# A graph kernel with its first gather in the setup, sums scattered by 512 edges, a reordered first hop and narrower last node blocks

## What was changed

In `setup`, the index loads come first, `src` before `dst`; the weights of the last layer and the split bias leave for `first_hop`; the eight gathers of group 0 are issued there, and the block does not wait for them. In `edge_softmax` the fills of `none_rows` and `zeros` are made by VectorE behind the first normalisation, the sums are copied out of PSUM and scattered by halves, and each unit issues two gathers and two scatters. In `first_hop` the scan and the means of the group before come ahead of a group's normalisation. In `hop_and_nodes` 23 blocks of 4096 nodes are followed by five with 16, 8, 8, 8 and 8 rows in each partition, and a block's result is stored one block later.

```diff
+LEAD = 23
+BLOCKS = [(m * P * NK, P, NK) for m in range(LEAD)]
+for parts, k in ((P, NK // 2), (P, NK // 4), (P, NK // 4), (106, NK // 4), (106, NK // 4)):
+    BLOCKS.append((BLOCKS[-1][0] + BLOCKS[-1][1] * BLOCKS[-1][2], parts, k))
+NT = len(BLOCKS)
...
# setup, GpSimd
-                pool.wait_ge(filled, 6)
-                for to, frm in layer_weights(range(1, G)):
-                    pool.dma_start(to, frm).then_inc(m_loaded, 16)
-                pool.wait_ge(m_loaded, 16 * 5 * (G - 1))
+                pool.wait_ge(v_out, 1)
+                pool.sem_inc(pool_gate, 1)
+                for k in range(T):
+                    pool.indirect_dma_start(x_all[:, k, :], None, x, bass.IndirectOffsetOnAxis(ap=src_t[:, k:k + 1], axis=0)) \
+                        .then_inc(x_full[0], 16)
...
# setup, ScalarE
+                act.wait_ge(s_loaded, 16 * 2)
+                act.dma_start(dstn[0:1, 1:CHUNK + 2], dst[0:CHUNK + 1].rearrange("(c e) -> c e", c=1)).then_inc(d_loaded, 16)
+                act.dma_start(dstn[1:full, :], bass.AP(dst.tensor, CHUNK - 1, [[CHUNK, full - 1], [1, CHUNK + 2]])).then_inc(d_loaded, 16)
...
# edge_softmax, GpSimd
-                        if t == 0:
-                            pool.wait_ge(f_copied, i + 1)
+                        if t % J == 0:
+                            pool.wait_ge(f_copied, Q * i + t // J + 1)
...
-                gather(0, range(T))
-                nc.gpsimd.memset(none_rows[:, :, 0:F], 0.0).then_inc(none_set, 1)
+                gather(1, range(T))
...
-                nc.gpsimd.memset(zeros[:, :], 0.0).then_inc(zeros_set, 1)
-                for i in range(1, AHEAD):
+                for i in range(2, AHEAD):
                     gather(i, range(T))
-                gathers = (range(0, 5), range(5, 6), range(6, 7), range(7, 8))
-                scatters = (range(0, 0), range(0, 3), range(3, 6), range(6, 8))
+                gathers = (range(0, 2), range(2, 4), range(4, 6), range(6, 8))
+                scatters = {3: (1, range(0, 2)), 0: (2, range(2, 4)), 1: (2, range(4, 6)), 2: (2, range(6, 8))}
...
# edge_softmax, ScalarE
                     if u == 0 and 0 <= i - 2 < NI:
-                        copy_f(i - 2)
+                        copy_f(i - 2, 1)
+                    if u == 2 and 0 <= i - 1 < NI:
+                        copy_f(i - 1, 0)
...
# edge_softmax, VectorE
                     norm(0, name)
+                nc.vector.memset(none_rows[:, :, 0:F], 0.0).then_inc(none_set, 1)
+                nc.vector.memset(zeros[:, :], 0.0).then_inc(zeros_set, 1)
...
# first_hop, VectorE
                 for i in range(NI + 1):
+                    if i == 4:
+                        split_b2()
+                    if i >= 1:
+                        scan(i - 1)
+                        means(i - 1)
                     if i < NI:
                         norm(i)
-                    if i >= 1:
-                        scan(i - 1)
-                    if i < NI:
                         layernorm_out(nc, dve, ls, i + 1, stage_all[:, tiles_of(i), 0:F], cc[:, :, :], rs[:, :])
-                    if i >= 1:
-                        means(i - 1)
...
# hop_and_nodes, SyncE
                     if m + S - 1 < NT:
                         load_nodes(m + S - 1)
                     load_edges(m)
-                    if m >= 1:
-                        store(m - 1)
+                    if m >= 2:
+                        store(m - 2)
+                store(NT - 2)
                 store(NT - 1)
```

More of the change, by code:

```diff
@@ L32 @@
 NK = 32
-NT = -(-N // (P * NK))
+LEAD = 23
[3 more added lines that the diff above has]
+NT = len(BLOCKS)
+assert BLOCKS[-1][0] + BLOCKS[-1][1] * BLOCKS[-1][2] == N
 XW = F + 1
@@ L75, in gnn_program @@
         gate, pool_gate = sem("gate"), sem("pool_gate")
-        m_loaded = sem("m_loaded")
         ident = sb("ident", [P, P])
@@ L89, in gnn_program @@
         x_all = sb("x_all", [P, NTL, F])
-        setup(nc, m_loaded, src, dst, keep_d, mask_d, a_tab, w_msg, b_msg, w_attn, b_attn, w1l, b1, w1r, w2l, b2, w2r,
-              ident, ones3, wts, out_sum, w1, b1c, epsc, w2g, w2n, b2r, src_t, row_t)
-        edge_softmax(nc, gate, pool_gate, x, efeat, mask_d, f_tab, ag_tab, ident, epsc, wts, out_sum, src_t, row_t, x_all)
+        x_full = [sem(f"x_full{k}") for k in range(RING)]
+        setup(nc, pool_gate, x, src, dst, keep_d, mask_d, a_tab, w_msg, b_msg, w_attn, b_attn,
+              ident, wts, out_sum, epsc, src_t, row_t, x_all, x_full)
+        edge_softmax(nc, gate, pool_gate, x, efeat, mask_d, f_tab, ag_tab, ident, epsc, wts, out_sum, src_t, row_t, x_all, x_full)
         with ExitStack() as hops:
@@ L102, in gnn_program, with setup @@
             need = hsb("need", [1, NT], i32)
-            first_hop(nc, gate, pool_gate, dst, f_tab, a_tab, keep_d, ident, epsc, src_t, need, x_all, g_all, stage_all, ag_all, rc_all)
+            first_hop(nc, gate, pool_gate, dst, w1l, b1, w1r, w2l, b2, w2r, ones3, w1, b1c, w2g, w2n, b2r, f_tab, a_tab, keep_d, ident, epsc, src_t, need, x_all, g_all, stage_all, ag_all, rc_all)
             hop_and_nodes(nc, gate, pool_gate, x, f_tab, a_tab, ag_tab, keep_d, out, ident, epsc, ones3, w1, b1c, w2g, w2n, b2r,
                           row_t, need, x_all, g_all, stage_all, ag_all, rc_all)
-def setup(nc, m_loaded, src, dst, keep_d, mask_d, a_tab, w_msg, b_msg, w_attn, b_attn, w1l, b1, w1r, w2l, b2, w2r,
-          ident, ones3, wts, out_sum, w1, b1c, epsc, w2g, w2n, b2r, src_t, row_t):
+def setup(nc, pool_gate, x, src, dst, keep_d, mask_d, a_tab, w_msg, b_msg, w_attn, b_attn,
+          ident, wts, out_sum, epsc, src_t, row_t, x_all, x_full):
     full = E // CHUNK
@@ L139, in setup @@
             sem(n) for n in ("v_keep", "v_end", "v_off", "v_offn", "v_prod", "v_row", "v_srcf", "v_mask", "v_sel", "turned", "v_out"))
-        v_b2, v_b2left, b2_loaded, l_loaded = (sem(n) for n in ("v_b2", "v_b2left", "b2_loaded", "l_loaded"))
         stored, stacked = sem("setup_stored"), sem("stacked")
[L143 to L152, removed]
         with nc.Block() as block:
@@ L155, in _ @@
             def _(sp):
[L156 to L161, removed]
+                sp.wait_ge(filled, 1)
+                sp.dma_start(srcn[0:full, :], src[0:full * CHUNK].rearrange("(c e) -> c e", e=CHUNK)).then_inc(s_loaded, 16)
+                sp.dma_start(srcn[full:NC, 0:rest], src[full * CHUNK:E].rearrange("(c e) -> c e", c=1)).then_inc(s_loaded, 16)
+                sp.wait_ge(filled, 3)
+                sp.dma_start(wts[0:F, :], w_attn).then_inc(w_loaded, 16)
+                sp.dma_start(wts[F:EK, :], b_attn.rearrange("(o c) -> o c", o=1)).then_inc(w_loaded, 16)
+                sp.dma_start(wts[M0:M0 + F, :], w_msg).then_inc(w_loaded, 16)
+                sp.dma_start(wts[M0 + F:M0 + EK, :], b_msg.rearrange("(o c) -> o c", o=1)).then_inc(w_loaded, 16)
+                sp.wait_ge(v_sel, 2)
+                sp.dma_start(wts[H0:SK, :], sel[:, :]).then_inc(stacked, 16)
+                sp.wait_ge(filled, 4)
                 sp.dma_start(a_tab[EP:EP + P, :], zrow[:, :]).then_inc(stored, 16)
@@ L166, in _ @@
                 sp.dma_start(keep_d.rearrange("o (c e) -> (o c) e", e=CHUNK), keep[:, :]).then_inc(stored, 16)
+                sp.wait_ge(w_loaded, 16 * 4)
+                sp.wait_ge(stacked, 16)
                 sp.wait_ge(stored, 16 * 3)
@@ L171, in _ @@
                 act.wait_ge(filled, 2)
[L172 to L190, removed]
+                act.wait_ge(s_loaded, 16 * 2)
+                act.dma_start(dstn[0:1, 1:CHUNK + 2], dst[0:CHUNK + 1].rearrange("(c e) -> c e", c=1)).then_inc(d_loaded, 16)
+                act.dma_start(dstn[1:full, :], bass.AP(dst.tensor, CHUNK - 1, [[CHUNK, full - 1], [1, CHUNK + 2]])).then_inc(d_loaded, 16)
+                act.dma_start(dstn[full:NC, 0:rest + 1], dst[full * CHUNK - 1:E].rearrange("(c e) -> c e", c=1)).then_inc(d_loaded, 16)
             @block.gpsimd
             def _(pool):
-                nc.gpsimd.iota(edge_no[:, :], [[1, CHUNK]], base=0, channel_multiplier=CHUNK).then_inc(iotas, 1)
                 nc.gpsimd.memset(ident[:, :], 0.0).then_inc(selected, 1)
@@ L232, in _ @@
                 nc.vector.tensor_copy(srcf[:, :], srcn[:, :]).then_inc(v_srcf, 1)
-                dve.wait_ge(d_loaded, 16 * 4)
+                dve.wait_ge(turned, 1)
+                nc.vector.tensor_copy(src_t[:, :].rearrange("p (c j) -> p j c", j=J), p_m[:, 0, 0:NTL].rearrange("p (j c) -> p j c", j=J)).then_inc(v_out, 1)
+                dve.wait_ge(d_loaded, 16 * 3)
                 dve.wait_ge(iotas, 1)
                 here = dstn[:, 1:CHUNK + 1]
+                nc.vector.tensor_tensor(is_end[:, :], here, dstn[:, 2:CHUNK + 2], ALU.not_equal).then_inc(v_end, 1)
@@ L246, in _ @@
                 nc.vector.scalar_tensor_tensor(off[:, :], off[:, :], float(N), edge_no[:, :], ALU.add, ALU.add).then_inc(v_row, 1)
[L247 to L256, removed]
+                dve.wait_ge(turned, 2)
@@ L257, in setup @@
```

(138 more changed lines are left out.)

40 lines of the change are left out of this document (18 added, 22 removed).

## The program it belongs to

```python
# N = 100000 nodes, E = 50000 edges sorted by dst, 16 features, 32 hidden
h = relu(layernorm(x))
w_m, w_a = (ef @ W_msg + b_msg).reshape(E, 16, 16), (ef @ W_attn + b_attn).reshape(E, 16, 16)
e1, e2 = w_m * h[src][:, :, None], w_a * h[src][:, :, None]
attn = exp(e2 - segment_max(e2, dst)[dst]); attn = attn / segment_sum(attn, dst)[dst]
x = x + segment_sum(e1 * attn, dst).sum(axis=1)
h = relu(layernorm(x))
def sage(h, W_l, b, W_r):                       # mean over the incoming edges
    return segment_mean(h[src], dst) @ W_l + b + h @ W_r
x = x + sage(relu(sage(h, W1_l, b1, W1_r)), W2_l, b2, W2_r)
```

## Baseline

| | |
|---|---|
| time, median of 3 runs | 2871.61 us (2869.0 to 2875.58) |
| profiled execution: time, span | 2867.22 us, 2864.6 us |
| PE busy | 1821.0 us (64%) |
| DVE busy | 1757.0 us (61%) |
| ACT busy | 989.8 us (35%) |
| POOL busy | 2160.5 us (75%) |
| edge phase, first gather to last scatter | 36.59 to 1315.49 us |
| first hop, gathers | 1325.27 us to the second hop's first at 1836.36 us |
| second hop, first gather to last scatter | 1836.36 to 2833.01 us |

### Profiler output for the unedited kernel

How to read it: one execution, slowest core, us unless ns; L and a number is a source line. 1 busy time by engine, 2 the same in 40 slices (tenths; PEclk the granted TensorE clock), 3 DMA queues, 4 the chain that set the end, 5 groups by cost and what they waited for, 6 DMA issues and landing times. The chain is left out here.

```text
span 2864.6 us, 23949 instructions
## 1 busy us (share of the span) xinstructions
PE 1821.0 (64%) x6027; PEld 1026.5 (36%) x6027; DVE 1757.0 (61%) x2543; ACT 989.8 (35%) x2013; POOL 2160.5 (75%) x2183
## 2 busy tenths in 40 slices
PE   1899999999999999991222223365566634343444
PEld 0454554455455455541112122233333322222222
DVE  2999999999999999992555444322222222222222
ACT  0666666666666666660000000000000001111111
POOL 5688888888888888856777777577777777777774
PEclk9999999999999999999999999965655555555556
DMA  4322111111111111100112112111111012223221
GB/s 145 94 83 68 31 31 31 31 31 30 23 31 31 31 31 31 29 13 12 20 21 21 21 21 21 32 13 13 14 15 13 14 28 69 83 73 87 68 76 52
DMA packets 192260, 113.23 MB, mean 40 GB/s; under 512 B 137789, under 2 KB 169202, under 8 KB 191102
## 3 DMA queue, kind: packets, MB, share of 16 engines
q1 hardware_dynamic: 128374, 91.62, 11.9%
q0 software_dynamic: 63200, 19.82, 6.3%
q10 hardware_dynamic: 552, 0.27, 0.0%
HBM read 72.02 MB, written 39.52 MB: 39 GB/s over the span
## 5 line engine op out<-in xcount | busy, mean ns | idle before, releaser
L403 POOL DMA_INDIRECT x_all<-in_x,src_t x392 | 377.2, 962 | 138.0 <-issue 124.9
L1002 POOL DMA_INDIRECT ag_tab<-ag_all,row_t x392 | 388.1, 990 | 119.5 <-issue 119.2
L989 POOL DMA_INDIRECT stage_all<-a_tab,g_all x392 | 369.9, 944 | 136.4 <-issue 119.2
L761 POOL DMA_INDIRECT g_all<-f_tab,src_t x392 | 374.7, 956 | 119.8 <-issue 119.8
L418 POOL DMA_INDIRECT f_tab<-f_all,row_t x392 | 384.5, 981 | 99.6 <-issue 95.9
L547 PE MATMUL p_e<-rows,wts 17*128 17x512 f32 x392 | 402.9, 1129 | 70.1 <-ACT al L480 70.1
L542 PE MATMUL p_hb<-rows,wts 16*128 16x512 f32 x392 | 404.5, 1133 | 1.1 <-ACT rows L464 0.8
L551 PE MATMUL p_wm<-rows,wts 17*128 17x512 f32 x392 | 401.5, 1125 | 0.5 <-DVE e L608 0.5
L561 PEld LDWEIGHTS p_f<-out_sum,ratio 128*128 128x128 f32 x1568 | 341.8, 330 | 154.6 <-issue 154.6
L561 PE MATMUL p_f<-out_sum,ratio 128*128 128x16 f32 x1568 | 352.3, 375 | 10.1 <-ACT f_all L498 7.3
L777 PE MATMUL h_pt<-ident,stage_all 128*17 128x128 f32 x392 | 91.4, 413 | 386.9 <-DVE stage_all L302 386.9
(11 more groups left out here) (130 smaller groups left out, 3116.9 us busy)
## 6 DMA issues: line engine op xcount, KB each, us to landing
mask_b<-mask_d SPq DMA_DIRECT2D x49, 512.0 KB, 4.0
ag_tab<-zeros SPq DMA_DIRECT2D x8, 1568.0 KB, 8.0
x_all<-ag_tab SPq DMA_DIRECT2D x24, 512.0 KB, 4.2
f_tab<-none_rows SPq DMA_DIRECT2D x8, 833.0 KB, 8.6
x_all<-f_tab SPq DMA_DIRECT2D x24, 272.0 KB, 3.1
x_all<-in_x,src_t POOLq DMA_INDIRECT x392, 2.4
f_tab<-f_all,row_t POOLq DMA_INDIRECT x392
g_all<-f_tab,src_t POOLq DMA_INDIRECT x392, 2.4
```

The source lines that it names most:

```text
L403: pool.indirect_dma_start(x_all[:, k, :], None, x, bass.IndirectOffsetOnAxis(ap=src_t[:, k:k + 1], axis=0)) \
L761: pool.indirect_dma_start(g_all[:, k, :], None, f_tab[0:N, :], bass.IndirectOffsetOnAxis(ap=src_t[:, k:k + 1], axis=0)) \
L989: pool.indirect_dma_start(stage_all[:, k, F:LK], None, a_tab, bass.IndirectOffsetOnAxis(ap=g_all[:, k, F:XW].bitcast(i32), axis=0)) \
L1002: pool.indirect_dma_start(ag_tab, bass.IndirectOffsetOnAxis(ap=row_t[:, k:k + 1], axis=0), ag_all[:, k, :], None) \
```

## On the chip

New time over old: 0.9955, so close to no change.

The changed kernel took 2857.51 us (median of 10 runs, 2853.27 to 2860.98) against 2869.64 us (10 runs): a ratio of 0.9955, 95% interval 0.9945 to 0.9965, about 12 us less. The forecast was 23.5 us less.

What follows compares the result with a forecast made beforehand. VectorE and GpSimd were taken as almost never idle in the edge phase, GpSimd's indirect DMAs as bounding the hops, the last blocks' chain the end. 28 + 4.5 + 3 - 12 = 23.5 us less gave 2848 us, range 2837 to 2859.

Steps and rivals of the forecast that it cites:

- the earlier start of the edge phase: Start of the edge phase: block opens near 24 us instead of 35, second group near 41.5; 28 us less, give or take 4.
- an earlier start is worth its full length: Edge phase: work taken from inside gains nothing, an earlier start or end gains its full length; the unit period stays.
- the rival named in the forecast: Edge phase: halved evacuations stretch the 6.2 us unit by 0.2 us, 196 times, 39 us; time 2887; chance of slower 0.03.
- The end of the edge phase: After the last ratio: ten scatters instead of twelve at 1.26 us each, ratio up to 2 us sooner; 4.5 us less.
- The end of the first hop: First hop's end: the last but one group's scan no longer stands between last gather and last scan; 3 us less.
- The last node blocks: Kernel's end: five blocks, three serialised with their load, take 35.5 us against 23.5; 12 us more, near zero if waits overlap.

## Looking back

### Why the prediction was right in direction and about twice too large

The forecast was 2848 us, 23.5 us less than the 2871.6 us then measured; the kernel took 2857.5, 12.1 us less than 2869.6. The numbers for single stretches below come from one profiled execution of each kernel; those two differ by 8.9 us.

**The main cause of the gain is the earlier start of the edge phase.** VectorE's first maximum scan began at 41.78 us in place of 70.66, 28.9 us sooner; 28 were forecast. The setup ended 7 us sooner, the eight gathers of the first group (10 us) were already issued in it, and the second group's gathers no longer followed the fills on GpSimd (6.5 us) or landed behind their stores (from the end of the last gather to its use 6.9 us before, 1.4 after). With the fills back ahead of those gathers alone, the first scan came 11.1 us later and the kernel took 2864.4 us. The other 17 us, the shorter setup and the eight gathers in it, are read from the two traces; no run put them back. That 28 came out so well is partly luck: the phase was to open near 24 us and opened at 29, and from there to the second group it took 12 us where the forecast had 17.5.

**The step that failed: that an earlier start is worth its full length, the time for a unit staying as it was.** Two things took 10.9 us of the 28.9. The fills' transfers now delay the third group, for which VectorE waited 2.9 us once. And a group of four units took 25.28 us in place of 25.07, 8 us over 39 groups. GpSimd has the same 16 indirect DMAs and four ratios in a group of either kernel, but it paces the phase, and its cycle depends on their order: in the changed kernel the first scatter behind a ratio takes 1.03 us and the others 0.96 to 0.98, while the last gathers in the old order's run of five take 0.94. The old order has such a run and one scatter fewer that follows a ratio, and its 16 take 15.56 us in place of 15.74. With the old order of issue alone put back, a group took 25.07 us again and the kernel 2853.3 us, with the copies still halved; so the rival named in the forecast, that the halved copies stretch a unit by 0.2 us, had the right sign, four times the size and the wrong cause. With one scatter in eight left out a group took 24.75 us, which is VectorE's own pace: it had no idle time, and GpSimd now waited before its ratios. I had read both engines as busy without idle time, and did not ask which of them paced the other.

How GpSimd's pace reaches VectorE is to be read in the rows: no wait between them is listed. An operation of 0.26 us with both inputs in SBUF, the squares of the normalisation, begins inside GpSimd's ratio and ends 0.16 us behind it in all 39 groups, 0.79 us long in the changed kernel; in the kernel before it is another such operation, the centring, with 0.62 us. The Trainium skill, "SBUF — State Buffer", section "Who interferes with whom", has that a VectorE instruction with two SBUF inputs contends with a GpSimd instruction that reads SBUF. The Trainium skill, "SBUF — State Buffer", section "Summary: rules for kernel authors", has that the one issued second stands until the first is done. The trace agrees with both here.

**The end of the edge phase** was forecast at 4.5 us sooner. From the last ratio to the last scatter it took 13.8 us in place of 17.6, and 1.6 us were gained just ahead of it: 5.4 us in all. The forecast counted 12 scatters behind the last ratio; there are 13, and ten after, so that three at 1.26 us fell away and not two. Against the old order of issue, which keeps 13 behind the ratio, the even split still lost: the phase ended at 1292.1 us against 1289.3.

**The end of the first hop** was forecast at 3 us and measured 2.7 (14.5 us in place of 17.2 from the last gather to the next stage). Not foreseen was that the gathers themselves took 499.1 us in place of 493.9. 25 of 392 took over 1.1 us, in place of 10, and 24 of the 25 had begun inside the comparison of the count, a VectorE operation of 0.69 us with both inputs in SBUF. The new order puts it where gathers start: 25 began inside it, 24 of them long, against 18 before, of which ten began in its last 0.2 us and were hardly held. With the old order put back there were 15, and the gathers took 2.4 us less, but 3.0 us more followed them: the reorder as a whole is worth nothing (2856.7 us against 2857.5).

**The last node blocks** were forecast to lose 12 us and lost 11.8: from the last scatter to the end it took 43.3 us in place of 31.6. The cause is the one forecast, but that the sizes agree is luck. The five narrow blocks were put at 10.7, 8.4, 8.4, 4.0 and 4.0 us, 35.5 in all, and took 12.8, 10.3, 10.1, 4.7 and 4.2, 42.1 in all. Two things that the forecast left out made up for it: the last wide block's addition began 2.2 us ahead of the last scatter's end in place of 0.2, and the span ended 3.5 us behind the last block's addition in place of 8.2. SyncE's load of a block's sums stands behind a node load that waits for the addition of the block before, so blocks ran one behind the other, at 12.8 us for half and 10.3 us for a quarter of the rows. With the wide blocks put back alone the tail was 31.5 us and the kernel took 2847.3 us; with the narrow blocks kept and only the two loads exchanged it was 30.3 us and 2844.2 us.

### What to carry to other kernels

Where two engines both show no idle time, find out which of them paces the other before a gain is carried through the phase: look for an operation that is longer than its equals and ends with one of the other engine, and take one instruction away from each in turn. Smaller last blocks pay only if their loads are free to run ahead; look at what stands ahead of a load in its issuing queue, not only at the load's own condition. A transfer moved off one stage's wait meets the next one, so follow it on by one group.

### What the runs showed that was not expected

- The order in which GpSimd issues the same 16 indirect DMAs and four ratios changes their cycle by 0.2 us in 25. Each gather in a run costs least, 1.25 us from start to start; behind a scatter it costs 1.28. Why was not tried.
- Indirect DMAs on GpSimd become longer when they begin inside a VectorE operation with two SBUF inputs. In the first hop of the changed kernel 24 of 25 gathers that began inside the 98x512 comparison took over 1.1 us, and none of 96 that began inside a scan of PSUM data. Each of the 24 ended 0.81 to 0.82 us behind the comparison, so what a gather loses is what is left of the comparison when it begins, less some 0.12 us. Among the scatters of the second hop all 44 long ones began inside such an operation (14 of 14 in the squares of 512 elements) and ended 0.83 us behind it, and none of the 24 that began inside a reduction was long. One of the 24 gathers:

```profile
1500.95 0.68 DVE L823 TENSOR_TENSOR h_under<-h_dst,h_until 98x512 f32<-98x512 int32 x1
...
1501.21 1.24 POOL L756 DMA_INDIRECT g_all<-f_tab,src_t  x1 [0.30 <-issue]
```

- The section "Who interferes with whom" of the Trainium skill's page "SBUF — State Buffer" tells of a probe in which a DMA issued from GpSimd was stalled by a copy and not by `tensor_tensor`. For these indirect DMAs the measurement differs: 24 of the 25 gathers that began inside a `tensor_tensor` with both inputs in SBUF were stretched by it.
